# Edgeless rows of the last network moved between passes, and a scatter from SBUF in the last convolution

## The edit

The output pass goes: in g8 the slot rows stay in SBUF, in four buffers, and GpSimd scatters a block's rows four steps after it gathered that step's block. Rows b leave g8: in g3 and g4 they go one layer further through a second set of stages, in g4 and g5 again, so that they have passed the layer of g7 by the end of g5; the last layer's three parts of 33, 33 and 32 blocks go with g5, g6 and g7, one block every third step. Passes now take a list of further node sets, and their stages are put behind rows a's on VectorE, and ahead of rows a's evacuation on ScalarE; g1 and g2, with the same rows b as before, get that order too. The diff is cut to its core.

```diff
+def pipeline(eng, stages):
+
+    stages = [(fn, lag, blocks, every[0] if every else 1) for fn, lag, blocks, *every in stages]
+    for t in range(max(lag + (blocks - 1) * every + 1 for _, lag, blocks, every in stages)):
+        for fn, lag, blocks, every in stages:
+            n, off = divmod(t - lag, every)
+            if off == 0 and 0 <= n < blocks:
+                fn(Block(n // UNROLL, n % UNROLL, n == blocks - 1))
...
                 m = self.m_
                 nc.scalar.wait_ge(m.factored, b.n + 1)
-                if b.after(2):
+                if self.scatters:
+                    if b.after(UNROLL):
+                        nc.scalar.wait_ge(scattered[b.s4], past(scattered[b.s4]) + b.turn * CH * DMA)
+                elif b.after(2):
                     nc.scalar.wait_ge(m.stored[b.s], b.pair * DMA)
-                self.norm.scale(self.o_s[b.s], self.norm_in[b.s], b).then_inc(m.finished, 1)
-
-        def graph_pass(tag, k, m, weight, bias, to, table=None, table_k=None, after=True, index=None, own_a=None, own_b=None,
-                       residual_a=None, residual_b=None, last_w=None, last_bias=None, to_a=None, to_b=None,
-                       keep_rows=False, bias_col=None):
+                self.norm.scale(self.o_s[b.n % len(self.o_s)], self.norm_in[b.s], b).then_inc(m.finished, 1)
+
+
+
+            def scatter(self, b):
+
+                nc.gpsimd.wait_ge(self.m_.finished, b.n + 1)
+                for c in range(CH):
+                    nc.gpsimd.indirect_dma_start(
+                        self.to, bass.IndirectOffsetOnAxis(ap=idx_out[:, b.n * CH + c:b.n * CH + c + 1], axis=0),
+                        self.o_s[b.s4][:, c * D:(c + 1) * D], None, bounds_check=N - 1, oob_is_err=False
+                    ).then_inc(scattered[b.s4], DMA)
+
+            def scatters_done(self):
+                for s in range(UNROLL):
+                    nc.gpsimd.wait_ge(scattered[s], past(scattered[s]) + blocks_in(NBA, s, UNROLL) * CH * DMA)
+
+
+
+            def on(self, lag, every, *stages):
+                return [(fn, lag + own_lag, self.r.blocks, every) for fn, own_lag in stages]
+
+            def loads(self, lag, every):
+                return self.on(lag, every, (self.load, 0), *([(self.load_residual, 1)] if self.normal else []))
+
+            def stores(self, lag, every):
+                return self.on(lag, every, (self.store, 4 if self.deep else 3 if self.normal else 2))
+
+            def vector_stages(self, lag, every):
+                if self.deep:
+                    return self.on(lag, every, (self.factors, 3), (self.last_rows, 2), (self.variance, 2))
+                if self.normal:
+                    return self.on(lag, every, (self.factors, 2), (self.rows, 1), (self.variance, 1))
+                return self.on(lag, every, (self.rows, 1)) if self.after else self.on(lag, every, (self.rows, 0)) if self.plain else []
+
+            def tensor_stages(self, lag, every):
+                if self.deep:
+                    return self.on(lag, every, (self.multiply_turned, 1), (self.multiply_b, 2), (self.turn, 0))
+                return [] if self.plain else self.on(lag, every, (self.multiply, 1), (self.turn, 0))
+
+            def scalar_stages(self, lag, every):
+                if self.deep:
+                    return self.on(lag, every, (self.evacuate_b, 1), (self.evacuate, 0), (self.normalise, 3), (self.root, 2))
+                if self.normal:
+                    return self.on(lag, every, (self.evacuate, 0), (self.normalise, 2), (self.root, 1))
+                if self.plain:
+                    return self.on(lag, every, (self.relu_out, 0))
+                if self.after:
+                    return self.on(lag, every, (self.evacuate, 0), (self.relu_out, 1))
+                return self.on(lag, every, (self.copy_out, 1), (self.evacuate, 0))
+
...
+        def graph_pass(tag, k, m, weight, bias, to, table, index, after=True, table_k=None, own_a=None, residual_a=None,
+                       last_w=None, last_bias=None, keep_rows=False, bias_col=None, scatters=False, others=()):
+
...
+                nodes = []
+                for lag, every, follows, what in others:
+                    node = Node(sb, ps, **what)
+                    node.follows = follows
+                    nodes.append((node, lag, every))
...
+                        if scatters:
+                            pipeline(pool, [(gather, 0, NBE), (na.scatter, 4, NBA)])
+                            na.scatters_done()
+                        else:
+                            pipeline(pool, [(gather, 0, NBE)])
 
...
+                        stages = [(keep_row, 0, NBE)] if keep_rows else []
                         if deep:
-                            stages = [*in_a((na.factors, 3)), *in_b((nb.factors, 3)), *in_a((na.combine, 0)),
-                                      *in_a((na.last_rows, 2)), *in_b((nb.last_rows, 2)), *in_a((na.variance, 2)),
-                                      *in_b((nb.variance, 2))]
+                            stages += in_a((na.factors, 3), (na.combine, 0), (na.last_rows, 2), (na.variance, 2))
                         elif normal:
-                            stages = [*in_a((na.factors, 2)), *in_b((nb.factors, 2)), *in_a((na.combine, 0)),
-                                      *in_a((na.rows, 1)), *in_b((nb.rows, 1)), *in_a((na.variance, 1)),
-                                      *in_b((nb.variance, 1))]
+                            stages += in_a((na.factors, 2), (na.combine, 0), (na.rows, 1), (na.variance, 1))
                         elif keep_rows:
-                            stages = [(keep_row, 0, NBE), *in_a((na.combine, 0)), *in_b((nb.rows, 1)), *in_a((na.rows, 1))]
+                            stages += in_a((na.combine, 0), (na.rows, 1))
                         elif after:
-                            stages = [*in_a((na.combine, 0)), *in_b((nb.rows, 1)), *in_a((na.rows, 1)), *in_a((na.out_rows, 1))]
+                            stages += in_a((na.combine, 0), (na.rows, 1), (na.out_rows, 1))
                         elif plain:
-                            stages = [*in_b((nb.rows, 0)), *in_a((na.combine, 0)), *in_a((na.rows, 0)), *in_a((na.out_rows, 0))]
+                            stages += in_a((na.combine, 0), (na.rows, 0), (na.out_rows, 0))
                         else:
-                            stages = [*in_a((na.combine, 0)), *in_a((na.rows, 0)), *in_a((na.out_rows, 1))]
-                        edges.begin(bias_row)
+                            stages += in_a((na.combine, 0), (na.rows, 0), (na.out_rows, 1))
+                        for node, lag, every in nodes:
+                            stages += node.vector_stages(lag, every)
+                        edges.begin(bias_rows)
                         pipeline(dve, stages)
...
                     def _(act):
-                        if plain:
-                            stages = in_b((nb.relu_out, 0))
-                        elif deep:
-                            stages = [*in_a((na.evacuate_b, 1)), *in_b((nb.evacuate_b, 1)), *in_b((nb.evacuate, 0)),
-                                      *in_a((na.evacuate, 0)), *in_a((na.normalise, 3)), *in_b((nb.normalise, 3)),
-                                      *in_a((na.root, 2)), *in_b((nb.root, 2))]
+                        stages = []
+                        if deep:
+                            stages += in_a((na.evacuate_b, 1))
+                        for node, lag, every in nodes:
+                            stages += node.scalar_stages(lag, every)
+                        if not plain:
+                            stages += in_a((na.evacuate, 0))
+                        if deep:
+                            stages += in_a((na.normalise, 3), (na.root, 2))
                         elif normal:
-                            stages = [*in_b((nb.evacuate, 0)), *in_a((na.evacuate, 0)), *in_a((na.normalise, 2)),
-                                      *in_b((nb.normalise, 2)), *in_a((na.root, 1)), *in_b((nb.root, 1))]
-                        elif after:
-                            stages = [*in_b((nb.evacuate, 0)), *in_a((na.evacuate, 0)), *in_b((nb.relu_out, 1))]
-                            if keep_rows:
-                                stages += in_a((na.relu_out, 1))
-                        else:
-                            stages = [*in_b((nb.copy_out, 1)), *in_b((nb.evacuate, 0)), *in_a((na.evacuate, 0))]
-                        pipeline(act, stages)
-            end_pass(gathered)
-
-        graph_pass("g1", D, D, w["L0_gnn_W1"], brow["L0_gnn_b1"], wide1, table=xs, table_k=D + 1, index=idx_src, own_a=xa,
-                   own_b=a["x"], keep_rows=True)
-        graph_pass("g2", D, D, w["L0_gnn_W2"], brow["L0_gnn_b2"], x1, table=wide1, index=row_src, residual_a=xa,
-                   residual_b=(a["x"], 0))
+                            stages += in_a((na.normalise, 2), (na.root, 1))
+                        elif keep_rows:
```

(85 more changed lines are left out.)

145 lines of the change are left out of this document (61 added, 84 removed).

## What the kernel has to compute

```python
def _gcn_conv(h, W, b, row, col, norm, num_nodes):
    h = h @ W
    msg = h[row] * norm[:, None]
    agg = jax.ops.segment_sum(msg, col, num_segments=num_nodes)
    return agg + b
...
    h = jax.nn.relu(_gcn_conv(x, W1, b1, row, col, norm, n))   # 128 -> 64
    h = jax.nn.relu(_gcn_conv(h, W2, b2, row, col, norm, n))   # 64 -> 32
    h = jax.nn.relu(_gcn_conv(h, W3, b3, row, col, norm, n))   # 32 -> 16
    h = jax.nn.relu(_gcn_conv(h, W4, b4, row, col, norm, n))   # 16 -> 32
    h = jax.nn.relu(_gcn_conv(h, W5, b5, row, col, norm, n))   # 32 -> 64
    h = jax.nn.relu(_gcn_conv(h, W6, b6, row, col, norm, n))   # 64 -> 128
    return h @ Wf + bf
...
    x = _layernorm(x + _L3_gnn_ref(x, edge_index, batch0, ...), axis=-1)
```

## Where the time went without the edit

| what | value |
|---|---|
| median of three runs | 12743.1 us |
| the profiled execution: its own time, its span | 12752.06 us, 12740.0 us |
| busy TensorE matmul / VectorE / ScalarE / GpSimd | 51% / 68% / 47% / 56% of the span |
| granted TensorE clock, mean | 0.672 |
| g2, from the join of g1's tail to its own | 1954 to 3080 us |
| g4, g5, g6, g7, each | about 595 us |
| g8 | about 11110 to 12190 us |
| the scatter pass | about 12190 to 12740 us |

### Profiler output for the unedited kernel

One profiled execution on the slowest core, in us unless ns is written; L12 is line 12 of the kernel. 1 busy time (PEld: TensorE's weight loads), 2 busy tenths in 40 slices (PEclk: granted clock), 3 DMA queues, 4 the chain that ended last, 5 costly groups with the idle time before them and its releaser, 6 DMA issues. The chain is left out here.

```text
span 12740.0 us, 142984 instructions
## 1 busy us (share of the span) xinstructions
PE 6459.4 (51%) x32428; PEld 5421.2 (43%) x32428; DVE 8685.1 (68%) x34467; ACT 5947.5 (47%) x14065; POOL 7136.2 (56%) x6603
## 2 busy tenths in 40 slices
PE   1141666665666465667745655564310344577710
PEld 0011555554555455567745555453210123355510
DVE  2174778997666799989989999444444445599920
ACT  0001445564666799989856666211100111177720
POOL 5701443333777678866646666455666666633357
PEclk6575887676788655568867777555555556699955
DMA  3237766664222377744424444332221223356632
GB/s 95 85 128 261 239 232 218 237 234 171 70 70 70 126 221 219 221 137 141 140 87 141 137 140 139 99 107 73 59 46 40 50 56 103 112 190 200 200 110 75
DMA packets 1048016, 1746.43 MB, mean 137 GB/s; under 512 B 308045, under 2 KB 538248, under 8 KB 1047106
## 3 DMA queue, kind: packets, MB, share of 16 engines
q1 hardware_dynamic: 811264, 1412.97, 33.2%
q0 software_dynamic: 175936, 218.82, 7.2%
q10 hardware_dynamic: 59970, 105.49, 2.5%
HBM read 1013.98 MB, written 733.73 MB: 137 GB/s over the span
## 5 line engine op out<-in xcount | busy, mean ns | idle before, releaser
L1256 POOL DMA_INDIRECT g_got<-scaled,row_src x2352 | 2224.7, 946 | 1897.7 <-issue 661.3
L596 PE MATMUL g_a_p_z<-sb_L_gnn_W,g_a_u_t 128*128 128x128 f32 (+3 forms) x2574 | 688.2, 417 | 1269.8 <-issue 376.3
L1163 ACT COPY g_b_u_t<-g_b_p_t 128x1024 f32<-128x1024 f32 (+3 forms) x490 | 358.6, 732 | 1815.1 <-PE g_b_p_t L587 732.5
L596 PE MATMUL g_b_p_z<-sb_L_gnn_W,g_b_u_t 128*128 128x128 f32 (+2 forms) x4890 | 1138.3, 402 | 42.5 <-issue 40.6
L884 DVE SCALAR_TENSOR_TENSOR g_sums<-g_got,first,g_sums 128x128 f32<-128x128 f32 (+3 forms) x3136 | 872.3, 278 | 398.1 <-DVE g_sums L888 140.0
L596 PEld LDWEIGHTS g_a_p_z<-sb_L_gnn_W,g_a_u_t 128*128 128x128 f32 (+1 forms) x2574 | 519.6, 285 | 1457.4 <-issue 665.2
L888 DVE SCALAR_TENSOR_TENSOR g_sums<-g_sums,cont,g_got 128x128 f32<-128x128 f32 (+3 forms) x3128 | 883.9, 283 | 239.4 <-DVE g_sums L884 159.4
L596 PEld LDWEIGHTS g_b_p_z<-sb_L_gnn_W,g_b_u_t 128*128 128x128 f32 x4890 | 978.2, 288 | 116.6 <-issue 90.3
L1256 POOL DMA_INDIRECT g_got<-xs,idx_src x392 | 370.8, 946 | 953.0 <-POOLq L184 567.9
L1256 POOL DMA_INDIRECT g_got<-wide,row_src x392 | 370.8, 946 | 732.1 <-DVE g_a_own L1018 601.6
L587 PE MATMUL g_b_p_t<-ident,g_b_own 128*128 128x128 f32 (+1 forms) x2445 | 485.7, 334 | 430.1 <-DMA g_b_own<-in_x 388.6
(11 more groups left out here) (479 smaller groups left out, 23008.8 us busy)
## 6 DMA issues: line engine op xcount, KB each, us to landing
raw<-gb_acc SPq DMA_DIRECT2D x98, 768.0 KB
xs<-f_o ACTq DMA_DIRECT2D x97, 516.0 KB
f_x<-in_x ACTq DMA_DIRECT2D x97, 512.0 KB
g_b_own<-in_x SPq DMA_DIRECT2D x97, 512.0 KB
wide<-g_b_o SPq DMA_DIRECT2D x97, 512.0 KB
g_b_own<-wide SPq DMA_DIRECT2D x97, 512.0 KB
g_b_res<-in_x SPq DMA_DIRECT2D x97, 512.0 KB
x<-g_b_o SPq DMA_DIRECT2D x97, 512.0 KB
```

Of the source, the lines that this page charges most:

```text
L596: last = nc.tensor.matmul(dst_psum[0:p, q * g * width:(q * g + n) * width], turned_tile[0:n * k, q * P:q * P + p], weight[0:n * k, 0:n * w ...
L1163: last = nc.scalar.copy(to, source)
L1256: pool.indirect_dma_start(got[b.s4][:, c * row:(c + 1) * row], None, table, bass.IndirectOffsetOnAxis(ap=index[:, b.n * CH + c:b.n * CH + ...
```

## Expected

It took VectorE to bound g8, GpSimd the scatter pass, and no engine to be full in g4 to g7. Terms -585 + 315 + 45 + 285 = +60 us gave about 12,800 us, range 12,580 to 13,000 (8 in 10).

## Timing with the edit

New time over old: 1.0394, so slower.

The kernel became slower: 13243.6 us (median of eight runs, 13223.7 to 13273.4) against 12743.7 us (12721.0 to 12752.1), a ratio of 1.0394 with an interval of 1.0383 to 1.0405. The table puts the two profiled executions side by side, pass by pass; a pass is counted from the join of the tail of the pass before it (the copy into `g_joined`) to its own.

A forecast was written before the change was run, and what follows sets the result against it.

The forecast's parts named there:

- g2, by the new order of the stages: In g2, ScalarE's root of rows b before rows a's stages lays about 3 us a step bare, 98 steps: plus 285 us.
- g3 and g4, one more set of rows: In g3 and g4 together, the added rows b were estimated to cost 45 us.
- the last layer's rows b in g5 to g7: In g5, g6 and g7, about 5 us of VectorE a block, every third step: 315 us in all.
- g8, with the scatter pass gone: g8 without rows b and without a separate scatter pass: some 1,045 us in place of 1,630, minus 585 us.
- g1: The pass g1 was taken as unchanged.
- The prediction summed the same chain from durations: In g2: evacuation 0.59 us, four normalisations 1.64 us, two roots of about 0.3 us and handovers, about 3 us a step.
- I estimate 105 us for each pass: Price of the last layer's rows b in each of g5, g6 and g7, 315 us in all.
- The argument before it: In g5 to g7 the blocks fit in 18 us by busy time, but engines work in program order.
- the part that the prediction had named: In g5 to g7, last_rows on VectorE waits for TensorE at a clock of 0.50.
- The step of 10.4 us: In g8, GpSimd with four gathers and four scatters needs about 10.4 us a step; VectorE about 6 us.
- The strongest way to the other side: Deep blocks of g5 to g7 fit into VectorE's idle time, 30 us a pass, giving about 12,580 us; faster by over 0.2%: 0.40.

## Looking back

### Why the prediction was too low

The prediction was 12,800 us, slower by about 60 us; the direction was right, at a chance of 0.52 that the prediction itself gave it; the size was an eighth of the measured 500 us, and the range ended 244 us too low. Its terms against the spans of the profiled executions:

| term | predicted | measured |
|---|---|---|
| g2, by the new order of the stages | +285 | +268 |
| g3 and g4, one more set of rows | +45 | +16 |
| the last layer's rows b in g5 to g7 | +315 | +647 |
| g8, with the scatter pass gone | -585 | -399 |
| g1 | 0 | -22 |
| sum | +60 | +511 |

The miss of 451 us is the term of g5 to g7 (332 us) and g8 (186 us), less 68 us of the other three. The two smallest terms lie within what untouched passes differ from run to run (up to 70 us for g1 and g3).

**The main cause.** The last layer's rows b cost more in g5 to g7 than they gave back in g8. With these 98 blocks (the "deep blocks") and the scatters left out, g5 to g7 took 1788 us instead of 2412 us, so they cost 624 us there, 6.4 us each. In that run g8 took 657 us instead of the 1065 us of before, so by leaving they gave at most 408 us. That is 216 us lost on the move that was to be the gain. The other large part is g2: with the old order of its stages put back the kernel took 12999.6 us instead of 13243.6 us, and g2 1127 us instead of 1394 us (the same run put rows a's stages first in g5 to g7 and changed an order in g8, which made neither shorter).

**g2 was right in mechanism and in size.** ScalarE's root of rows b ends VectorE's step; with the evacuation, the normalisation and the root of rows a between that root and VectorE's next start, 2.57 us lie bare on VectorE in a step read from the trace, and 2.7 us a step in the sum (268 us over 98 steps). The prediction summed the same chain from durations and came to about 3 us. The Trainium skill, PSUM — Partial Sum Buffer, section Engine vs sequencer instructions, says that the queues of ScalarE, VectorE and GpSimd are strict FIFO. The trace agrees: in that step ScalarE stood idle for 1.59 us until it could take the root of rows b, although the transposes that rows a's evacuation needs were recorded as done more than 6 us before that root began.

**The failed step was "I estimate 105 us for each pass".** That was the price of the deep blocks in g5, g6 and g7, 315 us in all; it measured 647 us against the passes of before and 624 us against the same passes without them. The argument before it, that a deep block's work fits into VectorE's idle time and costs by the program order, named a right mechanism: VectorE was busy for half of g6. But the estimate named one place where an engine stands, VectorE before the deep sums, and there are more, and they follow one upon the other. In g6 VectorE waits 3.84 us for the deep block's matmuls and then works on the deep block before rows a, so GpSimd gets its buffers 9.02 us late; ScalarE's normalisation of 3.19 us stands before rows a's evacuation, and VectorE waits 4.08 us more. With the deep sums one step later, g5 to g7 became 77, 85 and 94 us shorter, 257 us together, which is the part that the prediction had named (in g7 rows a also stood first there). The rest was not in it. One part of it may be TensorE's clock: a deep block kept TensorE for 7.8, 9.2 and 8.8 us in g5, g6 and g7, at granted clocks of 0.64, 0.54 and 0.58, and for 5.2 us in g8 of before, at 0.94. No run held the clock, so what this costs stays open.

**What was missing: taking the standing away did not give the rest back.** With rows a put first on ScalarE, TensorE and SyncE, the deep sums one step and the deep stores three steps later, g5 to g7 took 2484 us, no less than the 2412 us of the change, and more than the 2156 us with the later sums as the main edit. GpSimd then issued twelve gathers without a break, and VectorE and ScalarE stood 8.7 to 8.9 us for results that TensorE was recorded to have finished 7.9 us before they went on (these ends are modelled); they went on 2.4 us after the last gather of the run. With the same orders and a wait of GpSimd for its own gathers, after every second block or after each, the three passes took 2061 us and the whole kernel 12495.6 us, a ratio of 0.9832 (0.9815 to 0.9848) to the kernel before. With such a wait alone and the change's orders they took 2366 us.

So the standing in program order is one cause, and something that goes with GpSimd's unbroken issuing is another, which came up as the first was taken away. A second pair of runs points the same way: in g7 the kernel with the later sums, where rows a also stood first, and the kernel without standing differ only in the deep store, two steps earlier or later. With the earlier store GpSimd issued in runs of four and eight and g7 took 715 us, with the later one in runs of twelve and g7 took 839 us. So an engine that stands can also help. A release is the semaphore update that lets a waiting engine go on, late when it comes over 2 us after the recorded end of what raises it. That the time is lost in late releases is argued and not shown: the kernel before had 13% of late releases in g4 and 8% in g7, and these passes took 618 and 593 us. What holds the releases stays open, and so do 273 of the 624 us.

**g8 was mis-sized by 186 us.** The step of 10.4 us was right for GpSimd's own issue: a step of four gathers and four scatters took 10.27 us. But the prediction took GpSimd to be full, and it stood 6.49 us in every third step for ScalarE's normalised rows, which gives 12.4 us a step. A scatter that comes too early is not the reason: six steps after the gathers instead of four, g8 took 1202 us and GpSimd stood as long. With the transfers broken by a wait in each step hardly a release came late, but the wait cost 2.3 us a step, and g8 took 1191 us instead of 1201 us, no more than g8 differs from run to run. So whether late releases set g8 stays open. The scatters gained nothing by their move: they cost 544 us within g8, where their own pass had taken about 550 us. Both ways GpSimd issues them one by one.

**The strongest way to the other side** that the prediction named was that the deep blocks fit into idle time for 30 us a pass, which gave 12,580 us. It did not happen: they cost 208 us a pass (624 / 3). With orders and breaks both in place they still cost 91 us a pass (2061 against 1788 us).

### What to carry to other kernels

Work that is moved into a pass with idle engines can cost far more than idle time suggests, by what its place in each engine's program order makes others wait: follow one step through every engine that takes a new stage, and count each wait and what then starts late behind it. If taking the standing away gives nothing back, look for the wait that has taken its place, and test two suspected causes together as well as alone: here the full set of orders alone made g5 to g7 72 us longer, the added waits alone made them 46 us shorter, and both together 351 us. Edits are also best added one at a time: the later sums had given 257 us, and what was added to them took that away again. Moving the transfers from one pass that GpSimd's issue bounded into another that it then bounded saved nothing.

### What the runs showed of the hardware

- Releases came late while GpSimd issued indirect transfers without a break. In g2 none came over 0.5 us late where the runs were of four, and some did in its first 50 us, in a run of 24; with runs of twelve, in g5 to g7 with rows a put first and the deep sums and stores later, 10 to 12% of the recorded ones came over 2 us late, and those were let go 2.4 us (median) after the last issue of the run. Breaking the runs into eights and fours by a wait cut g5 to g7 from 2484 us to 2061 us. In g4 runs of eight left a tenth late, as runs of twelve had. The connection is by time and by these edits; the mechanism stays open.
- A wait added on GpSimd's queue made g5 to g7 423 us shorter (2061 us against 2484 us with the same orders and no such wait): in g6 a pause of 1.69 us for landing after eight gathers stands against the 9.4 us (300.1 us in 32 waits) for which GpSimd had stood after twelve.
- An indirect gather of 128 rows took GpSimd 0.94 us, and 0.30 us passed before the next. The Trainium skill, Perfetto Trace Analysis, section DMA Instruction — SWDGE (GPSIMD), says that the recorded end of such an instruction is the end of making its descriptors, not of moving the data. The trace agrees: in one such pause, in g6, the landing came 1.69 us after the recorded end of the last gather.
